# Quantised values transposed as float32, subtile by subtile, between a tile's down and LoRA products

## Chip, core and metric

One core of a Trainium2 chip runs the whole program. The metric is the device time of one execution in microseconds.

## What is computed

x has 64 x 32 = 2048 tokens of 512 values. Layer 0 (a long convolution per head and an FFN with 1792 hidden columns) and layer 1 (an FFN with 1376 hidden columns and a LoRA of rank 16 chosen per batch row) are followed by a quantised linear layer. The change touches the end of layer 1 only:

```python
z  = lora_add(act @ W_down.T, act, A_down, B_down)        # 2048 x 512
zn = z * rsqrt(mean(z*z, -1) + 1e-5)
scale = 127.0 / clip(max(abs(zn), -1), 1e-5)
q  = clip(round(zn * scale), -128, 127)                   # integers
y  = (q / scale) @ ternary(W).T + b
out = x + z + gelu(y)
```

## The kernel before

The tokens are worked on in four tiles (t = 0 to 3) of 512, each of four subtiles of 128 tokens. Float32 products are made of three products of split values each (a high and a low part; `mm3`, lines 140 to 142). In the last chunk of layer 1 each engine has its own program in a fixed order, written out by hand, and semaphores hold the order between them.

TensorE (lines 786 to 858), for tile t: `ahead(t + 1)` makes the gate and up products of the next tile (banks `ps_gu`), and between them, from tile 2 on, `x_rows` (line 762), sixteen transposes that bring x of an older tile into `ps_d`. Then `lora_hidden` (bank `ps_t`), `down` (into `ps_d`), and a batch of twelve LoRA products into the same bank group (line 850; `ps_d` from `gu_hi` and `h_hi` in the trace), which waits for `r_tdl`, the masked LoRA values split by ACT and DVE (`h_lo`, line 1474).

DVE's `finish(t)` (line 1417) then reads `ps_d`: z into `z_new` (`zf`, 1424), the maximum of each row (1429), x added to z (1432), and `factors` (1403 to 1409). ACT squares (`statistics`, 1022) and later scales (`scaled`, 1036) in place; adding and taking away MAGIC = 3 * 2^22 rounds to integers. DVE's `clip` (1415) for tile t - 1 comes in iteration t, after h_lo of the LoRA values, h_lo of the next tile, the LoRA rows and a weight split, and before `finish(t)`. ACT's `to_bf16` (1048) takes MAGIC away and writes bfloat16 into `qb`, four operations per tile, each behind its clip. TensorE's `quantised(t)` (772) transposes one half tile (eight 128 x 128 blocks, bfloat16) into each of two banks (`ps_gu[2]` and `ps_t`), and ACT's `keep_quantised` (1053) copies each bank to `q_t`. `products` (813) multiplies `q_t` with the ternary weights, one subtile s at a time (sixteen in all), DVE adds the bias (1441), ACT makes the gelu (1097), and GpSimd (566) or DVE (1449) adds it to z, which SyncE stores. GpSimd also makes the sums a_hi + a_lo for `x_rows` (547), three buffers ahead.

`quantised(0)` stands in `ahead(3)` after the gate products; `quantised(1)` before `x_rows(2)` in iteration 3; `quantised(2)` and `quantised(3)` behind the last tile's products. The order on ACT in iteration t is: h_hi of the LoRA values, h_hi of the next tile, LoRA rows, weight split, `to_bf16(t - 1)`, `bd_split(t + 1)`, then `statistics(t)` and `keep_quantised(t - 1)` (the other way round for t = 2), the next Silu, `scaled(t)`.

Of the kernel before, what the change touches and what calls it, by code (L numbers as in the profile page):

```python
# [15 lines left out]
P = 128  # L43
# [36 lines left out]
def build(nc, x_t, par, d_row, length, idx, w0, sc0, w1, tab_a, tab_l, tab_bd, wq, bias, rowbase, out):  # L80
    with ExitStack() as top:
# [36 lines left out]
        ident_b = sb("ident_b", [P, P], BF16)  # L118
# [19 lines left out]
        def mm3(pe, out_ap, st_hi, st_lo, mv_hi, mv_lo, start, stop, skip=False):  # L138
# [43 lines left out]
        e_b, e_cc, e_qm, e_wp, e_wm, e_wq, e_ss, e_am, e_rt, e_cl, e_qb, e_tp, e_qt = (sem(n) for n in (  # L182
            "e_b", "e_cc", "e_qm", "e_wp", "e_wm", "e_wq", "e_ss", "e_am", "e_rt", "e_cl", "e_qb", "e_tp", "e_qt"))
# [66 lines left out]
        qb = z_new[:].bitcast(BF16)[:, :, 4 * TT:6 * TT]  # L250
# [34 lines left out]
        q_bank = [ps_gu[2].bitcast(BF16), ps_t[:].bitcast(BF16)]  # L285
# [25 lines left out]
        with nc.Block() as block:  # L311
# [257 lines left out]
            def _(pe):  # L569
# [202 lines left out]
                def quantised(t):  # L772

                    pe.wait_ge(r_adl, RL + min(t + 3, NT))
                    pe.wait_ge(q_tev, RL + (t + 3, t + 3, NT + 1, NT + 1)[t])
                    for j in range(2):
                        if t:
                            pe.wait_ge(e_qt, 2 * t - 1 + j)
                        pe.wait_ge(e_qb, 4 * t + 2 * j + 2)
                        for n in range(2 * KB):  # L780
                            last = pe.transpose(q_bank[j][:, n * P:(n + 1) * P], qb[:, j, n * P:(n + 1) * P], ident_b[:])
                        last.then_inc(e_tp, 1)
# [3 lines left out]
                def ahead(t):  # L786
# [14 lines left out]
                    if t == 3:  # L801
                        quantised(0)
# [4 lines left out]
                    if t:  # L807
                        pe.wait_ge(r_adl, RL + t)
                        if t == 3:
                            pe.wait_ge(e_qt, 1)  # L810
                        transposes(ps_gu[2], 1, RL + t)

                def products(first, end):

                    for s in range(first, end):
                        t = s // 4
                        pe.wait_ge(e_qt, s // 2 + 1)
# [9 lines left out]
                for t in range(NT):  # L827
                    m = ML + t
                    if t + 1 < NT:
                        ahead(t + 1)  # L830
                    else:
                        quantised(1)
                        x_rows(2)
                    pe.wait_ge(r_adl, RL + t + 1)
                    if t >= 2:
                        pe.wait_ge(e_qt, 2 * t - 2)
# [7 lines left out]
                    down(1, CL, t, m)  # L844

# [8 lines left out]
                quantised(2)  # L854
# [6 lines left out]
            def _(act):  # L861
# [177 lines left out]
                def to_bf16(t):  # L1039

                    for i in range(4):
                        act.wait_ge(e_cl, 4 * t + i + 1)
                        if t == 0:
                            act.wait_ge(s_u[0], ML + 3)
                        else:
                            act.wait_ge(e_tp, 2 * t)
                        at = slice((i % 2) * L, (i % 2 + 1) * L)
                        act.activation(qb[:, i // 2, at], z_sub(i), ACT.Copy, bias=-MAGIC).then_inc(e_qb, 1)

                def keep_quantised(t):  # L1050
                    for j in range(2):
                        act.wait_ge(e_tp, 2 * t + j + 1)
                        act.activation(q_t[:, j, t], q_bank[j], ACT.Copy).then_inc(e_qt, 1)
# [13 lines left out]
                for t in range(NT):  # L1067
# [10 lines left out]
                    if t:  # L1078
                        to_bf16(t - 1)
                    if t + 1 < NT:  # L1080
                        bd_split(t + 1)
                    if t == 2:
                        keep_quantised(t - 1)
                    statistics(t)
                    if t in (1, 3):
                        keep_quantised(t - 1)
# [15 lines left out]
                to_bf16(3)  # L1102
# [5 lines left out]
            def _(dve):  # L1108
# [173 lines left out]
                dve.wait_ge(s_id, 2)  # L1282
                dve.tensor_copy(ident_b[:], ident_f[:]).then_inc(s_id, 1)
# [133 lines left out]
                def finish(t):  # L1417

                    dve.wait_ge(q_bd, t + 1)
                    if t:  # L1420
                        dve.wait_ge(e_qb, 4 * t)
# [135 lines left out]
```

## Time and profile before

| | us |
|---|---|
| median of 3 runs | 1183.92 (1183.47 to 1184.62) |
| span of the profiled execution | 1183.3 |
| TensorE busy | 1100.2 |
| DVE busy | 541.0 |
| ACT busy | 306.6 |
| GpSimd busy | 139.0 |

The profiled execution is given by its span, from the first to the last instruction; the runs' times are 0.6 us longer at the median. Busy times are those of one execution. A matmul's duration overlaps that of the next, so the distance between starts tells how fast TensorE goes. The stretch in question is the last 110 us. The last chunk's LoRA batches start at 1080.62, 1102.20, 1123.67 and 1141.99 us.

### The profile page before, as it was taken

What the parts mean: (1) busy time and instruction counts of PE and PEld (TensorE: products, weight loads), DVE (VectorE), ACT (ScalarE), POOL (GpSimd) and SP (SyncE); (2) the same over time, 40 slices, a digit from 0 to 9 for tenths busy, and PEclk for the clock granted to TensorE, in tenths of its full rate; (3) what the DMA queues carried; (4) which work ended last, traced back from release to release, by engine and by line L of the source; (5) the groups of instructions that cost most, each with busy time, mean ns of one, the idle gap of its engine ahead of it and who ended that gap; (6) DMA issues with size and microseconds to landing.
All of it is one profiled execution on the core that took longest, in us unless ns stands there. A gap on an engine that the chain in (4) does not pass through costs nothing.

```text
span 1183.3 us, 13353 instructions
## 1 busy us (share of the span) xinstructions
PE 1100.2 (93%) x5306; PEld 900.6 (76%) x5306; DVE 541.0 (46%) x652; ACT 306.6 (26%) x486; POOL 139.0 (12%) x184
## 2 busy tenths in 40 slices
PE   0689999999999999999999999999999999997774
PEld 0467778888888888888888888888888888886651
DVE  6423534444334344444564334343353343456876
ACT  1222222121211212122342122221222221123665
POOL 7300000000000000000031010100101001013425
PEclk9989999999999999999989999999999999998987
DMA  5322301010010101011041012112102111022103
GB/s 203 127 71 71 106 1 54 1 45 9 0 53 0 53 0 53 0 33 56 14 147 55 27 54 80 42 38 80 53 27 93 40 68 65 27 87 91 46 1 142
DMA packets 19213, 65.42 MB, mean 55 GB/s; under 512 B 3922, under 2 KB 4210, under 8 KB 18930
## 3 DMA queue, kind: packets, MB, share of 16 engines
q1 hardware_dynamic: 13554, 39.88, 9.3%
q0 software_dynamic: 5632, 25.17, 6.7%
q8 instruction: 18, 0.29, 0.1%
q14 instruction: 9, 0.07, 0.0%
HBM read 60.76 MB, written 4.28 MB: 55 GB/s over the span
## 4 chain that ended last, share of the span: by engine, by line
PE 88%; DVE 4%; POOL 3%; issue 2%; ACT 2%; DMA 1%; DVEq 0%; POOLq 0%; ACTq 0%
PE ps_gu L141 18%; PE ps_gu L140 18%; PE ps_gu L142 17%; PE ps_d L140 8%; PE ps_d L141 8%; PE ps_d L142 8%; PE ps_t L599 3%; PE ps_gu L599 3%; PE ps_t L140 1%; PE ps_t L142 1%; PE ps_t L141 1%; POOL sm L412 1%; PE ps_gu L822 1%; DVE h_lo L1474 1%; PE ps_t L713 1%
## 5 line engine op out<-in xcount | busy, mean ns | idle before, releaser
L140 PE MATMUL ps_gu<-a_hi,gu_hi 128*128 128x512 f32 x800 | 318.7, 398 | 3.2 <-DVE a_lo L1213 3.2
L141 PE MATMUL ps_gu<-a_lo,gu_hi 128*128 128x512 f32 x800 | 317.8, 397 | 0.0
L142 PE MATMUL ps_gu<-a_hi,gu_lo 128*128 128x512 f32 x800 | 315.9, 395 | 0.0
L140 PEld LDWEIGHTS ps_gu<-a_hi,gu_hi 128*128 128x128 f32 x800 | 152.6, 191 | 36.3 <-DVE a_lo L1213 3.4
L142 PEld LDWEIGHTS ps_gu<-a_hi,gu_lo 128*128 128x128 f32 x800 | 151.3, 189 | 34.8
L141 PEld LDWEIGHTS ps_gu<-a_lo,gu_hi 128*128 128x128 f32 x800 | 151.9, 190 | 30.7
L1328 DVE TENSOR_TENSOR s_act<-s_act,ps_gu 128x512 f32<-128x512 f32 x44 | 30.2, 687 | 193.7 <-PE ps_gu L142 193.4
L1235 DVE TENSOR_TENSOR s_act<-s_act,ps_gu 128x512 f32<-128x512 f32 x56 | 38.5, 687 | 168.2 <-PE ps_gu L142 168.2
L308 POOL DMA_INDIRECT lr_raw<-in_tab_l,rows x48 | 45.9, 956 | 367.7 <-PE ps_t L713 347.2
L140 PE MATMUL ps_d<-h_hi,dn_hi 128*128 128x512 f32 x224 | 87.8, 392 | 0.0
L141 PE MATMUL ps_d<-h_lo,dn_hi 128*128 128x512 f32 x224 | 87.5, 391 | 0.0
L142 PE MATMUL ps_d<-h_hi,dn_lo 128*128 128x512 f32 x224 | 87.4, 390 | 0.0
L894 ACT ACTIVATE s_act<-ps_gu 128x512 f32<-128x512 f32 x56 | 33.5, 597 | 174.9 <-PE ps_gu L142 174.9
L1274 DVE TENSOR_TENSOR acc<-acc,ps_d 128x2048 f32<-128x2048 f32 x24 | 54.9, 2287 | 49.7 <-PE ps_d L142 49.5
L898 ACT ACTIVATE h_hi<-s_act 128x512 fp32r<-128x512 f32 x56 | 35.4, 632 | 159.8 <-DVE s_act L1235 159.8
L308 POOL DMA_INDIRECT ar_raw<-in_tab_a,rows x8 | 8.1, 1018 | 552.8 <-PE ps_d L142 484.5
L957 ACT ACTIVATE s_act<-ps_gu 128x512 f32<-128x512 f32 x44 | 26.3, 598 | 176.8 <-PE ps_gu L142 176.8
L140 PE MATMUL ps_d<-dn_hi,h_hi 128*128 128x512 f32 x176 | 68.8, 391 | 0.2 <-DVE acc L1432 0.2
L141 PE MATMUL ps_d<-dn_lo,h_hi 128*128 128x512 f32 x176 | 68.7, 391 | 0.0
L142 PE MATMUL ps_d<-dn_hi,h_lo 128*128 128x512 f32 x176 | 68.5, 389 | 0.0
L963 ACT ACTIVATE h_hi<-s_act 128x512 fp32r<-128x512 f32 x44 | 27.8, 632 | 151.7 <-DVE s_act L1328 150.3
L1374 DVE TENSOR_TENSOR acc<-acc,ps_d 128x2048 f32<-128x2048 f32 x20 | 45.8, 2288 | 36.3 <-PE ps_d L142 36.3
(219 smaller groups left out, 1634.6 us busy)
## 6 DMA issues: line engine op xcount, KB each, us to landing
raw<-in_w SPq DMA_DIRECT2D x26, 768.0 KB, 5.7
toep<-krev SPq DMA_DIRECT2D x3, 2048.0 KB, 7.9
acc<-in_x_t SPq DMA_DIRECT2D x1, 4096.0 KB, 17.9
out<-acc SPq DMA_DIRECT2D x16, 256.0 KB, 2.0
toep<-krev SPq DMA_DIRECT2D x2, 1024.0 KB, 7.3
w_all<-in_wq SPq DMA_DIRECT2D x1, 1024.0 KB, 10.4
raw<-in_wq SPq DMA_DIRECT2D x4, 256.0 KB, 4.3
lr_raw<-in_tab_l,rows POOLq DMA_INDIRECT x48, 4.0
```

The costliest lines, as they stand in the source:

```text
L140: pe.matmul(out_ap, st_hi, mv_hi, start=start, stop=False, skip_group_check=skip)
L141: pe.matmul(out_ap, st_hi, mv_lo, start=False, stop=False, skip_group_check=skip)
L142: return pe.matmul(out_ap, st_lo, mv_hi, start=False, stop=stop, skip_group_check=skip)
L308: return pool.indirect_dma_start(out=dst, out_offset=None, in_=table, in_offset=bass.IndirectOffsetOnAxis(ap=group, axis=0))
L599: last = pe.matmul(bank[:, i, d:KB, :], toep[:, hh, L - P * (d + 1):L - P * d], acc4[:, 0:KB - d, :, t * HPT + hh], start=(d == 0), stop=True,
L894: act.activation(s_act[:, f], ps_gu[G_BANK[f]], ACT.Silu).then_inc(s_silu[f], 1)
L898: act.activation(h_hi[:, f], s_act[:, f], ACT.Copy).then_inc(s_hh[f], 1)
L963: act.activation(h_hi[:, f], s_act[:, f], ACT.Copy).then_inc(s_hh[f], 1)
L1235: dve.tensor_tensor(s_act[:, f], s_act[:, f], ps_gu[U_BANK[f]], ALU.mult).then_inc(s_mul[f], 1)
L1274: dve.tensor_tensor(acc_tile[t], acc_tile[t], ps_d[:].rearrange("p k (b h) -> p k b h", h=HPT), ALU.add).then_inc(s_ev, 1)
L1328: dve.tensor_tensor(s_act[:, f], s_act[:, f], ps_gu[U_BANK[f]], ALU.mult).then_inc(s_mul[f], 1)
L1374: dve.tensor_tensor(zt, zt, ps_d[:], ALU.add).then_inc(s_ev, 1)
```

## The change

The quantised values are no longer converted to bfloat16 by ACT before the transposes. TensorE transposes the clipped float32 values of one subtile (four blocks) into one bank, alternating between the two banks, and the copy from PSUM to `q_t` takes MAGIC away and writes bfloat16. `to_bf16`, its buffer `qb`, its semaphore and the bfloat16 identity are gone. `quantised(t - 1)` now stands in iteration t between `down` and the LoRA products, and `keep_quantised(t - 1)` where `to_bf16(t - 1)` stood.

```diff
-        q_bank = [ps_gu[2].bitcast(BF16), ps_t[:].bitcast(BF16)]
+        q_bank = [ps_gu[2], ps_t[:]]
                 def quantised(t):
                     pe.wait_ge(r_adl, RL + min(t + 3, NT))
-                    pe.wait_ge(q_tev, RL + (t + 3, t + 3, NT + 1, NT + 1)[t])
-                    for j in range(2):
-                        if t:
-                            pe.wait_ge(e_qt, 2 * t - 1 + j)
-                        pe.wait_ge(e_qb, 4 * t + 2 * j + 2)
-                        for n in range(2 * KB):
-                            last = pe.transpose(q_bank[j][:, n * P:(n + 1) * P], qb[:, j, n * P:(n + 1) * P], ident_b[:])
+                    pe.wait_ge(q_tev, RL + min(t + 3, NT + 1))
+                    for i in range(4):
+                        s = 4 * t + i
+                        if s >= 2:
+                            pe.wait_ge(e_qt, s - 1)
+                        pe.wait_ge(e_cl, s + 1)
+                        for k in range(KB):
+                            at = (i % 2) * L + k * P
+                            last = pe.transpose(q_bank[i % 2][:, k * P:(k + 1) * P], zf[:, i // 2, at:at + P], ident_f[:])
                         last.then_inc(e_tp, 1)
...
-                    if t == 3:
-                        quantised(0)
...
                         if t == 3:
-                            pe.wait_ge(e_qt, 1)
+                            pe.wait_ge(e_qt, 3)
...
-                        quantised(1)
                         x_rows(2)
...
                     down(1, CL, t, m)
+                    if t:
+                        quantised(t - 1)
...
                 products(2, 3)
-                quantised(2)
                 x_rows(3)
                 products(3, 7)
                 quantised(3)
                 products(7, NSUB)
...
-                def to_bf16(t):
-                    for i in range(4):
-                        act.wait_ge(e_cl, 4 * t + i + 1)
...
+                def keep_quantised(t):
+                    for i in range(4):
+                        act.wait_ge(e_tp, 4 * t + i + 1)
+                        at = slice((i % 2) * L, (i % 2 + 1) * L)
+                        act.activation(q_t[:, i // 2, t, at], q_bank[i % 2], ACT.Copy, bias=-MAGIC).then_inc(e_qt, 1)
...
                     if t:
-                        to_bf16(t - 1)
+                        keep_quantised(t - 1)
...
-                    if t == 2:
-                        keep_quantised(t - 1)
                     statistics(t)
-                    if t in (1, 3):
-                        keep_quantised(t - 1)
...
-                dve.tensor_copy(ident_b[:], ident_f[:]).then_inc(s_id, 1)
...
                     if t:
-                        dve.wait_ge(e_qb, 4 * t)
+                        dve.wait_ge(e_tp, 4 * t)
```

The waits of `products` and `lora_hidden` on `e_qt` are renumbered, since it now counts subtiles.

## Rows read from the trace of the kernel before

**Rows 1.** The page's first part: busy time, share of the span and instructions.
```profile
PE 1100.2 (93%) x5306; PEld 900.6 (76%) x5306; DVE 541.0 (46%) x652; ACT 306.6 (26%) x486; POOL 139.0 (12%) x184
```

**Rows 2.** Waits from 1074 us on: who waited for whom, total us, times, longest.
```profile
PE ps_d L140 <- DVE h_lo L1474: 11.3, 4, 3.9
```

**Rows 3.** Chain that ended last, 1100 to 1124 us: start us, us, what.
```profile
1113.02 0.67 PE ps_d L769 x4
...
1116.12 3.05 DVE am L1404
```

**Rows 4.** Timeline around tile 1's batch: start us, us, engine, line, operation, [idle <-releaser].
```profile
1102.20 0.74 PE L140 MATMUL ps_d<-gu_hi,h_hi 128*128 128x512 f32 x1 [3.87 <-DVE h_lo L1474]
1104.05 2.19 ACT L1048 ACTIVATE z_new<-z_new 128x512 bf16<-128x512 f32 x4 [2.47 <-DVE z_new L1415]
1106.84 2.29 DVE L1424 TENSOR_TENSOR z_new<-acc,ps_d 128x2048 f32<-128x2048 f32 x1 [1.82 <-PE ps_d L142]
1110.10 0.62 PE L781 MATMUL ps_gu<-ident_b,z_new 128*128 128x128 bf16 x8
1111.01 0.61 PE L769 MATMUL ps_d<-ident_f,dn_f 128*128 128x128 f32 x4
1111.45 0.60 PE L769 MATMUL ps_d<-ident_f,raw 128*128 128x128 f32 x4
1113.02 0.65 PE L769 MATMUL ps_d<-ident_f,dn_f 128*128 128x128 f32 x4 [0.53 <-POOL dn_f L547]
```

**Rows 5.** Timeline around tile 2's batch.
```profile
1123.67 0.80 PE L140 MATMUL ps_d<-gu_hi,h_hi 128*128 128x512 f32 x1 [2.86 <-DVE h_lo L1474]
1124.92 2.19 ACT L1048 ACTIVATE z_new<-z_new 128x512 bf16<-128x512 f32 x4 [1.24 <-DVE z_new L1415]
1129.19 2.29 DVE L1424 TENSOR_TENSOR z_new<-acc,ps_d 128x2048 f32<-128x2048 f32 x1 [3.30 <-PE ps_d L142]
1131.54 0.66 PE L769 MATMUL ps_d<-ident_f,raw 128*128 128x128 f32 x4 [1.21 <-DVE z_new L1424]
```

**Rows 6.** Timeline around tile 3's batch.
```profile
1141.99 0.50 PE L140 MATMUL ps_d<-gu_hi,h_hi 128*128 128x512 f32 x1 [1.86 <-DVE h_lo L1474]
1142.30 2.19 ACT L1048 ACTIVATE z_new<-z_new 128x512 bf16<-128x512 f32 x4 [1.09 <-DVE z_new L1415]
1146.45 2.29 DVE L1424 TENSOR_TENSOR z_new<-acc,ps_d 128x2048 f32<-128x2048 f32 x1 [1.86 <-PE ps_d L142]
```

**Rows 7.** Stretches: length, busy us (instructions) by engine, granted clock PEclk, DMA.
```profile
1102.20:1105.60 3.40, 3.40 (x8) 2.75 (x9) 2.82 (x7) 1.55 (x3) 0.00 (x0) 0.51 0.00 0
1123.70:1129.00 5.30, 5.30 (x13) 3.86 (x14) 2.19 (x6) 2.19 (x4) 0.00 (x0) 0.50 0.00 0
1129.70:1133.00 3.30, 2.10 (x24) 1.75 (x21) 3.30 (x3) 3.30 (x6) 0.72 (x1) 1.00 0.00 0
1133.00:1136.40 3.40, 2.67 (x18) 1.84 (x18) 3.40 (x2) 3.18 (x8) 3.40 (x4) 1.00 0.00 0
1159.20:1163.70 4.50, 4.50 (x11) 1.57 (x12) 2.15 (x4) 3.58 (x7) 2.65 (x3) 0.50 0.31 117
```

**Rows 8.** The same chain: one product at either clock (duration up to the next).
```profile
1103.36 0.43 PE ps_d L142
...
1106.81 0.23 PE ps_gu L140
```

**Rows 9.** Timeline of ACT: a Silu from PSUM.
```profile
1116.48 0.60 ACT L957 ACTIVATE s_act<-ps_gu 128x512 f32<-128x512 f32 x1
```

**Rows 10.** Timeline of the tail, all engines.
```profile
1151.57 1.00 ACT L1053 ACTIVATE q_t<-ps_gu 128x1024 bf16<-128x1024 bf16 x1
...
1153.97 0.16 DVE L1404 TENSOR_TENSOR am<-am,ra 128x4 f32<-128x4 f32 x1
...
1155.34 2.54 ACT L1036 ACTIVATE z_new<-z_new,cc 128x512 f32<-128x512 f32 x4
...
1166.46 2.86 ACT L1097 ACTIVATE gb<-yb 128x512 f32<-128x512 f32 x5
```

More of the change, by code:

```diff
@@ L117, in build @@
         rows = sb("rows", [P, NG], I32)
-        ident_b = sb("ident_b", [P, P], BF16)
         ones = sb("ones", [P, P])
@@ L179, in build @@
         q_td, q_tev = sem("q_td"), sem("q_tev")
-        e_b, e_cc, e_qm, e_wp, e_wm, e_wq, e_ss, e_am, e_rt, e_cl, e_qb, e_tp, e_qt = (sem(n) for n in (
-            "e_b", "e_cc", "e_qm", "e_wp", "e_wm", "e_wq", "e_ss", "e_am", "e_rt", "e_cl", "e_qb", "e_tp", "e_qt"))
+        e_b, e_cc, e_qm, e_wp, e_wm, e_wq, e_ss, e_am, e_rt, e_cl, e_tp, e_qt = (sem(n) for n in (
+            "e_b", "e_cc", "e_qm", "e_wp", "e_wm", "e_wq", "e_ss", "e_am", "e_rt", "e_cl", "e_tp", "e_qt"))
         e_w = [sem(f"e_w{i}") for i in range(2)]
@@ L249, in build @@
         zf = z_new[:, :, 0:2 * TT]
-        qb = z_new[:].bitcast(BF16)[:, :, 4 * TT:6 * TT]
         with ExitStack() as last_stage:
@@ L816, in products @@
                         t = s // 4
-                        pe.wait_ge(e_qt, s // 2 + 1)
+                        pe.wait_ge(e_qt, s + 1)
                         if s >= 2:
@@ L835, in _ @@
                     if t >= 2:
-                        pe.wait_ge(e_qt, 2 * t - 2)
+                        pe.wait_ge(e_qt, 4 * t - 4)
                     pe.wait_ge(q_tev, RL + t + 1)
@@ L1037, in scaled @@
                                        bias=MAGIC).then_inc(e_qm, 1)
-                def to_bf16(t):
+                def keep_quantised(t):
                     for i in range(4):
-                        act.wait_ge(e_cl, 4 * t + i + 1)
[L1043 to L1046, printed above, removed]
-                        at = slice((i % 2) * L, (i % 2 + 1) * L)
[L1048 to L1053, printed above, removed]
+                        act.wait_ge(e_tp, 4 * t + i + 1)
+                        at = slice((i % 2) * L, (i % 2 + 1) * L)
+                        act.activation(q_t[:, i // 2, t, at], q_bank[i % 2], ACT.Copy, bias=-MAGIC).then_inc(e_qt, 1)
                 def tile_rows(t):
@@ L1101, in _ @@
                 gelu(1, YD)
-                to_bf16(3)
                 gelu(YD, 5)
@@ L1280, in chunk @@
                                                   ALU.subtract).then_inc(s_wld[f], 1)
-                dve.wait_ge(s_id, 2)
-                dve.tensor_copy(ident_b[:], ident_f[:]).then_inc(s_id, 1)
                 masked(0)
```

## The prediction

> **What bounds the kernel now.** I read the page first: TensorE is busy in 93% of the span [rows 1]. The change touches only the last 110 us, so the question is where TensorE waits there. The waits from 1074 us on give it: the longest total is that of the LoRA products for the DVE subtraction h_lo, 11.3 us in four waits [rows 2]. After TensorE's down products of a tile, the masked LoRA values go DVE, ACT, DVE before the twelve LoRA products can start. Then I followed the chain of waits between two of these batches. For tile 2 it reads: last x transposes on TensorE, the DVE add, the factors (one operation of 3.05 us, stalled beside GpSimd's sums), the scaling and h_hi on ACT, h_lo on DVE, LoRA products [rows 3]. It starts again when a batch ends: the DVE addition into z_new begins at 1106.84, 1129.19 and 1146.45, right behind the batches of tiles 1, 2 and 3 [rows 4 to 6]. So whatever delays a batch of LoRA products delays the next tile and the end, one for one; whatever shortens TensorE's work elsewhere counts only where TensorE or something released by it ends the wait.
>
> Last, the granted clock: in the stretches after TensorE's pauses it is 0.50 to 0.51, the 1.2 GHz level, for 3.4 us behind the restart at 1102.20, for 4.5 us at the last products, and for 5.3 us and more behind the one at 1123.67 (it is 1.00 again from 1129.70, 6.0 us after the restart) [rows 7]. A 512-column product then issues every 0.43 us, at 2.4 GHz every 0.23 us [rows 8].
>
> **The change part by part.** Once per tile (three times ahead of a LoRA batch, once near the end):
>
> *Part 1, the wait moved in front of the LoRA products.* In the new order TensorE's queue has the 16 transposes of tile t-1 between the down products and the LoRA products of tile t. The first of them needs the first clipped subtile. DVE clips behind h_lo, the next tile's h_lo, the LoRA rows and a weight split, and the diff leaves DVE's order alone. The moment of release is on record: the removed ACT conversion waited for the same clip and started at 1104.05, 1124.92 and 1142.30; the LoRA batches started at 1102.20, 1123.67 and 1141.99 [rows 4 to 6]. The sum of the differences is 1.85 + 1.25 + 0.31 = 3.4 us. Queued behind the waiting transposes are only the LoRA products, and for them waits DVE's z_new addition, that is, the chain.
>
> *Part 2, the transposes and their copies.* float32 transposes come at 0.45 us for four (1111.01 to 1111.45, by the x rows); sixteen in bfloat16 take 0.91 (1110.10 to 1111.01) [rows 4]. The consumer of four starts 0.69 us after the first: the 0.67 of the chain at 1113.02 and a hand-over [rows 3]. A copy of 128x512 float32 from PSUM is not in the trace with bfloat16 output; the nearest rows are the Silu from PSUM to float32, 0.60 us [rows 9], and the removed copy of twice as many bfloat16 values, 1.00 us [rows 10]; between 0.50 and 0.63 (a conversion from SBUF, [rows 4], is four in 2.19 us), I take 0.60. There are two banks, so subtile 2 waits for the copy of 0, and 3 for that of 1. At 2.4 GHz: 0.69 to the first copy, 0.60 and 0.60 for two copies in a row on ACT, 0.05 hand-over, 0.45 to issue the last four: 2.4 us from the first transpose to the first LoRA product; the last copy is covered by the products. At 1.2 GHz TensorE itself is the longer side: four times twice 0.45, 3.6 us. In the pauses of tiles 1 and 2 TensorE has stood still for 3.9 and 2.9 us and longer now, and the clock was down when it resumed [rows 7], so I take 3.6 there. In tile 3 the pause is 1.9 us and the batch behind it began at full clock (its first product 0.50 us, against 0.74 and 0.80 in tiles 1 and 2 [rows 4 to 6]), so 2.4 there. Sum 9.6 us; bounds 7.2 (all fast) and 10.8 (all slow).
>
> *Part 3, the LoRA batches themselves.* Start of a batch to the DVE addition behind it: 4.64, 5.52, 4.46 us, together 14.6 [rows 4 to 6]. All fast it would be 12 x 0.23 + 0.2 = 3.0, all slow 12 x 0.43 + 0.2 = 5.4. The recovery of the clock, 3.5 to 6 us after a restart, is now spent largely on the transposes: 0 to 2.4 us of it are left, and each slow microsecond costs 0.47 of what it does. I take 3.5, 3.5 and 3.1, together 10.1: 4.5 us back. Bounds: 9.0 and 16.2.
>
> Here a rule speaks against that term. The rows show transposes alone at full clock: from 1129.70 to 1133.00 TensorE had 24 instructions, all transposes, with the granted clock at 1.00, and it stayed at 1.00 in the 3.4 us that followed [rows 7]. The Trainium skill, page "TensorE: Matmul & The Clock Gate", Part 4: PE-mode transpose, says that transposes do not count as a busy TensorE for the clock. By that rule the new transposes would not bring the clock back, which is the first rival below. By these rows the rule does not hold here.
>
> *Part 4, what is taken away on TensorE.* The bfloat16 transposes of tile 0 stood between the gate products and the x rows, on the chain of tile 2: 1110.10 to 1111.01, 0.9 us back [rows 4]. Those of tile 1 were followed by 1.21 us of waiting for DVE's z_new [rows 5], those of tile 2 by a shorter wait for the same: worth nothing, since the z_new addition is next. If it came 1.2 us earlier they would cost.
>
> *Part 5, ACT.* It loses four conversions per tile (2.19 us) and two copies of 1.0 us, and gains four of 0.60. In tiles 1 and 2 the removed copies stood ahead of waits for DVE (ACT waited again at the next clip and at the scaling), so 0. In tile 3 they were on the chain: two of 1.0 us from 1151.57, then the gelu table and one gelu, then the scaling at 1155.34 [rows 10]. Without them ACT is ready 1.9 us earlier, and the factors are late next; four short operations behind the one at 1153.97 they are complete at about 1154.8: at most 0.6 gained. But gelu 0 then ends at about 1153.5 (1155.4 less 1.9) and releases GpSimd's addition, of some 1.3 us, just ahead of DVE's multiplication at 1153.97 [rows 10], which has the form of the one stalled for 3.05 us beside GpSimd [rows 3]. It would end near 1155.0 and the scaling begin near 1155.6: +0.3. Bounds -0.6 and +0.4. The last tile's conversions stood between gelus 2 and 3 on ACT, which later waited for TensorE's transposes anyway, so they give nothing.
>
> *Part 6, the last tile's transposes.* On TensorE 2.4 us in place of 0.9, and the copies end about 0.6 us later, with the five gelus at 1166.46 and GpSimd's six additions behind them [rows 10]. The products behind them come 1.5 later; DVE's waits for them absorb some. I take +1.0; bounds 0 and +1.6.
>
> The removed DVE cast of the identity at the start (0.2 us) is one short operation 1.1 ms ahead and counts nothing.
>
> **Sum.** 3.4 + 9.6 - 4.5 - 0.9 + 0.3 + 1.0 = +8.9 us. The profiled span is 1183.3 us, the median of the runs 1183.9, so 0.6 us lie around the span: 1183.3 + 8.9 + 0.6 = 1192.8 us. All low bounds: 3.4 + 7.2 - 5.6 - 0.9 - 0.6 = +3.5 (1187.4). All high: 3.4 + 10.8 + 1.6 - 0.9 + 2.0 = +16.9 (1200.8).
>
> **The rivals.** *The clock stays down.* If the transposes with their short gaps don't bring it back, all rings take 3.6 and all batches 5.4 us: 3.4 + 10.8 + 1.6 - 0.9 + 1.3 = +16.2, 1200.1 us. Against it stands the stretch of transposes at 1.00 [rows 7]; for it, that tile 2's batch ran slow for 5.3 us though TensorE never paused in it. Chance 0.12. The skill's rule named above is this case.
>
> *The clock is up throughout.* If the restart by the first transposes falls late in a slow stretch, rings take 2.4 and batches 3.0: +3.5 to +5, about 1188.5 us. Against it: in tile 1 the slow stretch began with the restart. Chance 0.12.
>
> *A GpSimd stall falls away as well.* The 3.05 us operation in tile 2's factors [rows 3] gives back 2.9 us if the sums shift against it. Against it: x rows and sums release each other, so both move together. With the short case above about +1.5: 1185.5 us, within 0.2% of before, which is about what a measurement of this kernel can tell from no change. Chance 0.05.
>
> *The other side: the transposes fill TensorE's pause.* Between down and LoRA products TensorE stands still for 3.9, 2.9 and 1.9 us. If the clips were done by then, transposes would run there for nothing and keep the clock up: no part 1 or 2, batches 3.0 each (-5.6), -0.9, +1.3: -5.2, 1178.7 us. It decides from where the first clip ends 2.4 us before h_lo; it ends 1.85, 1.25 and 0.31 us after the batch's start instead. Chance 0.03.
>
> **How the numbers follow.** The forecast has 0.68. Slower by over 0.2%: 0.68 + 0.12 + 0.12 = 0.92; within 0.2% 0.05; faster 0.03. The range goes from the low sum (1187.4) to the high one (1200.8); it leaves out only the last two rivals and unlisted mishaps.
>
> **What would show it.** Right: TensorE's wait before the transposes is released by the DVE clip; its LoRA products start 2.4 to 3.6 us behind the first transpose; the batches take 3.0 to 4 us up to DVE's addition; the starts of the z_new additions move by about 4.3, then 6.2, then 7.6 us (parts 1 to 4, tile by tile); ACT goes from statistics to gelu without copies. Wrong: transposes starting before h_lo ends; granted clock 0.5 through whole batches; a copy from PSUM well off 0.60; the x rows after tile 1's batch not 0.9 us closer to it; or more than 2 us of difference from the end of tile 3's batch to the end.

## The result, and the profile after

| | before | after |
|---|---|---|
| median of the runs (us) | 1184.03 (1183.47 to 1184.62, 4 runs) | 1195.56 (1194.11 to 1198.19, 4 runs) |
| span of the profiled execution (us) | 1183.3 | 1193.8 |

The ratio is 1.0099 with an interval of 1.0084 to 1.0113: the changed kernel is 1% slower, and 11.5 us in the medians stand against a forecast of 8.9. ACT and DVE do less, and the whole takes longer. The first part of its page, beside [rows 1] (columns: engine, busy us, share of the span, instructions):

```profile
PE 1104.5 (93%) x5303; PEld 904.0 (76%) x5306; DVE 540.0 (45%) x651; ACT 300.4 (25%) x478; POOL 138.9 (12%) x184
```

ACT has lost 6.2 us of busy time and DVE 1.0, and neither helped the end. The waits from 1074 us on, to be read against [rows 2] (engine, operation, line, who was waited for: total us, times, longest):

```profile
DVE z_new L1379 <- PE ps_d L114: 16.9, 3, 6.4
...
PE ps_gu L754 <- DVE z_new L1370: 12.3, 3, 5.8
```

In tiles 1 to 3 TensorE's wait for h_lo has become a wait of the first transposes for a clipped subtile (12.3 us in three), and DVE's addition into z_new now waits 16.9 us for the batch. The lines of code are some 27 to 45 lower than before: transposes L754, products L112 to L114, clip L1370, addition L1379, copy L1015. Tile 1, the stretch that answers to [rows 4], in the timelines of DVE, TensorE and ACT (start us, duration, engine, line, operation, [idle before <-releaser]):

```profile
1097.94 4.40 DVE L1429 TENSOR_TENSOR h_lo<-s_act,h_hi 128x512 fp32r<-128x512 f32 x1 [0.70 <-ACT h_hi L1033]
1102.26 0.68 DVE L1287 TENSOR_TENSOR h_lo<-s_act,h_hi 128x512 fp32r<-128x512 f32 x1
1102.86 0.41 DVE L1293 TENSOR_TENSOR ad_lo<-ps_gu,ad_hi 128x256 fp32r<-128x256 f32 x1
1103.20 0.67 DVE L1339 TENSOR_TENSOR b_lo<-lr_raw,b_hi 128x512 fp32r<-128x512 f32 x1
1103.80 1.42 DVE L1370 TENSOR_SCALAR z_new<-z_new 128x512 f32<-128x512 f32 x4
...
1104.35 1.09 PE L754 MATMUL ps_gu<-ident_f,z_new 128*128 128x128 f32 x4 [5.82 <-DVE z_new L1370]
1105.23 1.06 PE L754 MATMUL ps_t<-ident_f,z_new 128*128 128x128 f32 x4
...
1107.75 0.77 PE L112 MATMUL ps_d<-gu_hi,h_hi 128*128 128x512 f32 x1
...
1105.48 0.60 ACT L1015 ACTIVATE q_t<-ps_gu 128x512 bf16<-128x512 f32 x1 [3.22 <-PE ps_gu L754]
...
1111.63 2.29 DVE L1379 TENSOR_TENSOR z_new<-acc,ps_d 128x2048 f32<-128x2048 f32 x1 [6.42 <-PE ps_d L114]
```

This is the loss (the lines are grouped by engine). The LoRA products could have begun when h_lo ended (1102.3), but the clips stand behind three more DVE operations. The transposes wait for the first clip, and the products for the transposes (3.40 us). One of those three operations, the one into ad_lo, is a release of its own: it reads the bank `ps_gu[2]`, the first that the transposes write, and the kernel makes them wait for it (`r_adl`). It ends at 1103.27, 0.95 us ahead of the first clip. So earlier clips alone could not have brought the transposes forward by more than that in this tile. The same in tile 2 and tile 3:

```profile
1128.87 0.63 PE L754 MATMUL ps_gu<-ident_f,z_new 128*128 128x128 f32 x4 [4.19 <-DVE z_new L1370]
1129.34 0.60 PE L754 MATMUL ps_t<-ident_f,z_new 128*128 128x128 f32 x4
1130.19 1.12 PE L754 MATMUL ps_gu<-ident_f,z_new 128*128 128x128 f32 x4 [0.25 <-ACT q_t L1015]
...
1131.81 0.78 PE L112 MATMUL ps_d<-gu_hi,h_hi 128*128 128x512 f32 x1
...
1148.82 0.63 PE L754 MATMUL ps_gu<-ident_f,z_new 128*128 128x128 f32 x4 [2.30 <-DVE z_new L1370]
```

And the stretches with their clock, beside [rows 7] (from:to, length, busy us and instructions of PE, PEld, DVE, ACT, POOL, then the granted clock):

```profile
1104.40:1107.70 3.30, 3.30 (x16) 2.92 (x17) 0.81 (x3) 1.62 (x3) 0.00 (x0) 0.50 0.00 0
1107.80:1109.20 1.40, 1.40 (x6) 1.11 (x5) 0.00 (x0) 0.67 (x2) 0.00 (x0) 0.50 0.00 0
1109.30:1111.40 2.10, 2.10 (x10) 1.71 (x9) 0.00 (x0) 0.00 (x0) 0.00 (x0) 0.94 0.00 0
1130.00:1133.20 3.20, 3.01 (x11) 2.77 (x12) 0.00 (x0) 1.82 (x4) 0.00 (x0) 0.50 0.00 0
```

In tile 1 the transposes ran at 0.50, the 1.2 GHz level, and the clock was back some 1.5 us after the products began. In tile 2 the first eight transposes ran fast (0.63 and 0.60 for four) and the clock fell inside the ring (1.12 for the third four). The ring is the sixteen transposes of a tile and their copies, taking turns in two banks.

### The profile page after: what moved, and what is told of

Read it like the earlier page. It is cut to its first block, busy times and chain, and to the rows that moved or that the text cites. A ratio compares the mean times of both kernels' runs of the same rounds, so it can differ in the third digit from the quotient of the medians.

```text
span 1193.8 us, 13333 instructions
## 1 busy us (share of the span) xinstructions
PE 1104.5 (93%) x5303; PEld 904.0 (76%) x5306; DVE 540.0 (45%) x651; ACT 300.4 (25%) x478; POOL 138.9 (12%) x184
## 3 DMA queue, kind: packets, MB, share of 16 engines
HBM read 60.76 MB, written 4.28 MB: 54 GB/s over the span
## 4 chain that ended last, share of the span: by engine, by line
PE 88%; DVE 4%; POOL 3%; issue 3%; DMA 1%; ACT 1%; POOLq 0%; DVEq 0%; ACTq 0%
PE ps_gu L113 17%; PE ps_gu L112 17%; PE ps_gu L114 17%; PE ps_d L112 8%; PE ps_d L113 8%; PE ps_d L114 8%; PE ps_t L570 3%; PE ps_gu L570 3%; PE ps_t L112 1%; PE ps_t L114 1%; PE ps_t L113 1%; POOL sm L383 1%; PE ps_gu L793 1%; PE ps_t L684 1%; POOL sm L380 1%
## 5 line engine op out<-in xcount | busy, mean ns | idle before, releaser
L112 PE MATMUL ps_gu<-a_hi,gu_hi 128*128 128x512 f32 x800 | 319.2, 399 | 3.2 <-DVE a_lo L1170 3.2
L114 PE MATMUL ps_gu<-a_hi,gu_lo 128*128 128x512 f32 x800 | 315.9, 395 | 0.0
L112 PEld LDWEIGHTS ps_gu<-a_hi,gu_hi 128*128 128x128 f32 x800 | 152.5, 191 | 36.4 <-DVE a_lo L1170 3.4
L114 PEld LDWEIGHTS ps_gu<-a_hi,gu_lo 128*128 128x128 f32 x800 | 151.8, 190 | 35.0
L112 PE MATMUL ps_d<-h_hi,dn_hi 128*128 128x512 f32 x224 | 87.8, 392 | 0.0
L114 PE MATMUL ps_d<-h_hi,dn_lo 128*128 128x512 f32 x224 | 87.4, 390 | 0.0
L112 PE MATMUL ps_d<-dn_hi,h_hi 128*128 128x512 f32 x176 | 68.8, 391 | 0.2 <-DVE acc L1387 0.2
L114 PE MATMUL ps_d<-dn_hi,h_lo 128*128 128x512 f32 x176 | 68.5, 389 | 0.0
```

The costliest lines, as they stand in the source:

```text
L112: pe.matmul(out_ap, st_hi, mv_hi, start=start, stop=False, skip_group_check=skip)
L114: return pe.matmul(out_ap, st_lo, mv_hi, start=False, stop=stop, skip_group_check=skip)
```

## The experiments

The theory after reading the result: *the place costs*. The transposes stand between h_lo and the LoRA products, on the chain, and their release is late; the form (float32, copy as conversion) costs little. The rivals: *the form costs* (twice the bytes through PSUM, twice the copies), *the wait is all* (only the late clips matter), and *GpSimd's sums are the root* (they stall DVE, and so everything behind it). All ratios are to the kernel before on the same chip. A fourth kernel, the new form in the old place, was not run, so what float32 transposes cost there is open. Differences between two edited kernels are taken between their ratios, 0.1% being 1.2 us.

### Place or form

First, after with the transposes moved behind the LoRA products, all else kept:

```diff
                     down(1, CL, t, m)
-                    if t:
-                        quantised(t - 1)
...
                     last.then_inc(q_bd, 1)
+                    if t:
+                        quantised(t - 1)
```

> The changed kernel with one move on TensorE: the LoRA products of a tile stand ahead of the transposes of the tile before, not behind them. Theory (the place costs, by the wait for the clips and the ring of transposes and copies ahead of the LoRA products): the LoRA batches start right behind h_lo again, which gives back 3.7 us; DVE's z_new addition then waits for the transposes behind the batch (2.4 to 2.9 us per tile, all clips done), and the batches run slow again (+2.8 us). Sum about -3.5 us against the changed kernel: 1192 us. Rival (the form costs, float32 transposes and copies from PSUM, wherever they stand): within 1 us of the changed kernel, 1195.5 us. Rival (the wait was all of it): 1186 us or less.

Measured: 1190.6 us, ratio 1.0067 (1.0047 to 1.0086), about 3.8 us under the change as it was, near the 3.5 of the theory; by the two intervals it can be 1 to 7 us. The profiled execution, of 1187.03 us, is the fastest of its four. TensorE and DVE in tile 1, and TensorE in tile 2:

```profile
1100.60 0.79 PE L112 MATMUL ps_d<-gu_hi,h_hi 128*128 128x512 f32 x1 [3.88 <-DVE h_lo L1429]
...
1105.46 0.63 PE L114 MATMUL ps_d<-gu_hi,h_lo 128*128 128x512 f32 x1
1105.89 0.89 PE L754 MATMUL ps_gu<-ident_f,z_new 128*128 128x128 f32 x4
...
1108.72 2.29 DVE L1379 TENSOR_TENSOR z_new<-acc,ps_d 128x2048 f32<-128x2048 f32 x1 [5.29 <-PE ps_t L754]
...
1124.59 0.50 PE L112 MATMUL ps_d<-gu_hi,h_hi 128*128 128x512 f32 x1 [2.88 <-DVE h_lo L1429]
...
1127.49 0.60 PE L754 MATMUL ps_gu<-ident_f,z_new 128*128 128x128 f32 x4
```

The late clip is now covered by the products. In tile 1 all twelve products run at the low clock (1100.60 to 1105.89), in tile 2 all twelve at full clock (2.90 us), which becomes important below. The addition into z_new overwrites what the transposes read, so it still waits, for PE ps_t L754. So this order gives back about a third of the loss; the ring stays on the chain as long as it stands anywhere between the clips and that addition.

Second, the other half: before's own form (conversion on ACT, bfloat16 transposes, two large copies) in the new place.

```diff
                     down(1, CL, t, m)
+                    if t:
+                        quantised(t - 1)
...
                     if t:
                         to_bf16(t - 1)
+                        keep_quantised(t - 1)
```

(The three old calls on either engine are taken out.)

> The kernel before with the new place alone: conversions to bfloat16 by ACT and half-tile bfloat16 transposes as before, but for tile t-1 between down and LoRA products of tile t, the copies straight behind the conversions. Theory (place): four conversions of 0.55 us follow the clips, so TensorE waits some 2.2 us from the first release and transposes for 0.5 to 0.9 us behind it: the LoRA batches start 2.7 to 3.2 us behind the release, as with float32 (3.4, 2.9, 2.6). The tail keeps its cheaper transposes (-1.0). 1194 us, at least 9 us over the kernel before. Rival (form): the cost stays with float32, so this one is within 3 us of the kernel before, 1187 us at most.

Measured: 1195.41 us, ratio 1.0107 (1.0089 to 1.0125), against 1.0099 (1.0084 to 1.0113) for the change. The new form in the new place is no slower than the old form there, and the old form in the new place is 12.6 us slower by the ratio than in its own. The rival of the form falls. Its ring is shorter, its release later, since conversions stand ahead of it:

```profile
1105.54 1.01 PE L781 MATMUL ps_gu<-ident_b,z_new 128*128 128x128 bf16 x8 [7.02 <-ACT z_new L1046]
1106.49 1.03 PE L781 MATMUL ps_t<-ident_b,z_new 128*128 128x128 bf16 x8
1107.28 0.78 PE L140 MATMUL ps_d<-gu_hi,h_hi 128*128 128x512 f32 x1
```

### How much is the ring, how much the wait

After with `range(0, KB, 2 if t < 3 else 1)` in place of `range(KB)`: half of the transposes of tiles 0 to 2 are left out.

> The changed kernel with two of the four transposes of each subtile left out in tiles 0 to 2 (half of the quantised values is not transposed; waits and copies stay). Theory (at the low clock TensorE is the longer side of the ring, and what the ring loses in slow time the batch behind it gains): first transpose to first LoRA product 2.4, 2.0 and 2.0 us (3.40, 2.94 and 2.63 before), so 2.5 us less; batches up to the z_new addition longer by 0.47 of that, 1.2 us: -1.4 us, 1194.1 us. Rival (transposes have no bearing on the clock): the batches keep their length, -2.5 us. Rival (ACT's copies set the ring): the ring keeps its length, no change.

Measured: 1191.38 us, ratio 1.0081 (1.0053 to 1.0108). The rings took 2.18, 1.92 and 1.79 us, together 3.1 less than after's, but the batches behind them 3.84, 4.28 and 4.61, together 0.9 more: by this reading the low clock that the transposes no longer absorb falls on the products. Net -2.2. This is between the expectations, and the interval holds both; it decides nothing. The two profiles show the trade between ring and batch, but 0.9 us is less than the clock moves a batch from one execution to another (below).

Then the wait: after with the four clips ahead of h_lo on DVE, in tiles 0 and 1 other PSUM banks for the transposes (with the waits that guard them), so that the operation into ad_lo no longer holds them, and ACT's copies ahead of its weight split.

```diff
+                    if t:
+                        clip(t - 1, range(4))
                     dve.wait_ge(r_tdh, t + 1)
...
-                    else:
-                        clip(t - 1, range(4))
...
+                    if t:
+                        keep_quantised(t - 1)
                     if t + 2 < NT:
                         b_split_last(t + 2)
-                    if t:
-                        keep_quantised(t - 1)
...
-        q_bank = [ps_gu[2], ps_t[:]]
+        q_banks = [[ps_gu[0], ps_gu[1]]] * 2 + [[ps_gu[2], ps_t[:]]] * 2
```

> The changed kernel with TensorE's pause really filled: DVE clips tile t-1 ahead of h_lo, ACT's copies stand ahead of the weight split, and the transposes of tiles 0 and 1 go into the banks of gate and up, which are free there. Theory: in tile 1 the transposes run while TensorE waited anyway and the batch starts as in the kernel before, at 1102 us; in tile 2 about 1.1 us later than before, in tile 3 about 0.9 us later (second half of the ring behind h_hi on ACT); 0.9 us back ahead of the x rows, 1.3 us more in the tail, and 0 to 5.6 us back from batches at full clock: between 1180 and 1186 us, so at least 9 us off the changed kernel. Rival (transposes don't keep TensorE's clock up): granted clock 0.5 through the batches of tiles 1 and 2, and 1186 us or more. Rival (form): over 1192 us.

Measured: 1184.13 us, ratio 1.0014 (1.0003 to 1.0024). Nearly the whole loss is gone, with the transposes in the same place. Clips, banks and copies moved together, and no run parts them; "early clips" below means all three. Tile 1, on DVE, TensorE and GpSimd:

```profile
1096.74 5.59 DVE L1376 TENSOR_SCALAR z_new<-z_new 128x512 f32<-128x512 f32 x4
1102.26 0.68 DVE L1437 TENSOR_TENSOR h_lo<-s_act,h_hi 128x512 fp32r<-128x512 f32 x1
...
1101.72 2.92 PE L758 MATMUL ps_gu<-ident_f,z_new 128*128 128x128 f32 x12 [3.16 <-DVE z_new L1376]
...
1097.66 1.28 POOL L518 TENSOR_TENSOR dn_f<-a_hi,a_lo 128x512 f32<-128x512 f32 x1
1098.90 1.26 POOL L518 TENSOR_TENSOR raw<-a_hi,a_lo 128x512 f32<-128x512 f32 x1
1100.12 1.25 POOL L518 TENSOR_TENSOR dn_f<-a_hi,a_lo 128x512 f32<-128x512 f32 x1
```

The four clips, 1.42 us elsewhere, took 5.59 beside three sums of GpSimd. So even here TensorE waited 3.16 us in tile 1. In tile 2 it waited 1.62, in tile 3 not at all, and those batches took 3.05 us, all at full clock. The Trainium skill, page "SBUF — State Buffer", section "Who interferes with whom", says that a DVE operation in a two-port mode, which `tensor_scalar` can enter, and a GpSimd operation block each other on the shared port pair for the whole of one instruction, and that `tensor_tensor` with both inputs in SBUF contends with a GpSimd operation that reads SBUF. Both rows agree that DVE stands still (5.59 here, h_lo's 4.40 in after), but each lasts through three sums and not one.

### GpSimd's sums as the root

If the stall of h_lo is what makes TensorE pause, take the sums away from it. Before, and then after, and then the early clips, each with GpSimd's additions released only when the LoRA products of a tile are done:

```diff
+                        if s == 4:
+                            pool.wait_ge(q_bd, 2)
+                        if s == 8:
+                            pool.wait_ge(q_bd, 3)
```

(and s = 2, 6, 10 released by `r_bdl` 2, 3, 4.)

> The kernel before with one thing moved: GpSimd's sums for the x rows wait for moments at which DVE has nothing with two SBUF operands on the chain (sums 0 and 1 behind the ternary weights, 2, 6 and 10 behind the split of the LoRA down rows, 4 and 8 behind the LoRA products). Theory (the pause that the change wants to fill is itself a stall of DVE behind GpSimd): h_lo of tile 0 takes 0.7 instead of 3.2 us, of tile 1 0.7 instead of 4.4, the factors of tile 2 lose 2.9 us; part of it is lost again where the sums now meet the split or come late for the x rows: 3 to 9 us off the kernel before, about 6. Rival (other waits, such as TensorE's own queue, are next at once): within 1 us of the kernel before.

> The changed kernel with the same move of GpSimd's sums. Theory: h_lo of tile 1 ends 3.7 us earlier, but the clips stay behind a weight split that waits for a transfer (landed at 1101 us in the kernel before), so the first transpose comes only 1.3 us earlier and the wait ahead of the LoRA products grows from 1.9 to over 4 us in tile 1; tile 2's factors give back 2.9 us. 3 to 5 us off the changed kernel, and 12 us or more over the kernel before with the same move. Rival (the stalls and the change's cost are independent): the same gain as in the kernel before, and the distance of 10.5 us to it stays.

> The early clips (clips ahead of h_lo, transposes of tiles 0 and 1 into the banks of gate and up) with the same move of GpSimd's sums. In the run with early clips alone the four clips of tile 1 took 5.59 us, the second one stalled beside GpSimd's sums. Theory: the clips now take 1.4 us, the ring runs at full clock from 1098 us and the LoRA products of tile 1 start by 1101 us (1104.3 without the move); 3 to 6 us off the run with early clips alone, 1179 us, but 2 to 4 us over the kernel before with the same move, since three rings of 2.4 us are only partly covered. Rival (early clips cover the transposes fully): no more than 1 us over the kernel before with the same move.

Measured: 1185.63 (ratio 1.0016, 1.0004 to 1.0028), 1196.06 (1.0107, 1.0078 to 1.0136) and 1185.14 (1.0009, 0.9997 to 1.0021). None gained: the theories' gains (6 us for the first, 3 to 5 and 3 to 6 for the others) were all wrong. The stall went as meant, and came back as other waits. DVE and TensorE of the first:

```profile
1090.35 1.12 PE L779 MATMUL ps_d<-ident_f,raw 128*128 128x128 f32 x4 [1.84 <-POOL raw L557]
...
1101.07 0.69 DVE L1484 TENSOR_TENSOR h_lo<-s_act,h_hi 128x512 fp32r<-128x512 f32 x1 [0.70 <-ACT h_hi L1081]
...
1101.81 0.50 PE L140 MATMUL ps_d<-gu_hi,h_hi 128*128 128x512 f32 x1 [0.15 <-DVE h_lo L1484]
```

h_lo takes 0.69, not 4.4, TensorE does not pause, the clock stays up. But h_lo *starts* at 1101.07, 3.3 us later than the 1097.7 or so of before: the x rows ahead of it waited 1.84 us for a sum, and so DVE's addition into acc behind them came 1.5 us late. From one z_new addition to the next took 25.27 us against 21.67. The sums are needed at a time, and gating them all behind the batch is too late. Between the first two kernels the distance stayed at 10.4 us. So the change's cost does not come from the sums; the rival of the second run was right in this, though not in the gain that it expected of both.

### Placing the sums

Before with the sums where neither h_lo nor the factors run: the first two after tile 1's LoRA rows, numbers 4 and 8 behind h_lo, 5 and 9 behind the clips; the ternary steps ahead of the weight split in tile 0; and the last tile's scaling ahead of the first gelus on ACT.

```diff
+                        if s in (4, 8):
+                            pool.wait_ge(r_tdl, s // 4 + 1)
+                        if s == 5:
+                            pool.wait_ge(e_cl, 4)
+                        if s == 9:
+                            pool.wait_ge(e_cl, 8)
...
-                gelu(0, 1)
                 scaled(3)
+                gelu(0, 1)
```

> The kernel before (bfloat16 transposes in their old places) with GpSimd's sums placed by what the last runs showed: sums 0 and 1 ahead of the last gather, while DVE is idle; 4 and 8 behind h_lo; 5 and 9 behind the clips, beside DVE's z_new addition; the ternary weights ahead of the weight split; the scaling of tile 3 ahead of the first gelu. Theory (later sums gave nothing because the x rows then came late and stood ahead of the up products): h_lo takes 0.7 us in tiles 0 and 1, the factors of tile 2 lose 2.9 us, and the x rows are not late: 2 us off in tile 0, 2.8 in tile 1, 2 to 3 in tile 2, about 1 in the tail: 6 us off the kernel before, 1178 us. Rival (any move of the sums is paid back): within 1 us of the kernel before.

Then the early clips, and the change itself, with the same placing (5 and 9 released by `q_bd`):

> The early clips (float32 transposes in the pause, tiles 0 and 1 in the banks of gate and up) with the same placing of sums, ternary weights and scaling. Theory: the ring runs in the pause at full clock (2.4 to 2.6 us), the LoRA products start 2 to 2.5 us behind the end of the down products instead of at once, but no transposes stand ahead of the x rows (-0.9) and the batches stay at full clock; within 2 us of the tuned kernel before, on either side: 1176 to 1180 us. Rival (transposes in float32 between down and LoRA products always cost): 4 us or more over the tuned kernel before.

> The changed kernel with the placing of sums, ternary weights and scaling that gave 0.9926 with the old transposes and 0.9927 with the early clips; the clips stay where the change left them, behind the weight split, and the transposes in the change's banks. It differs from the run with early clips (1174.9 us) only by the place of clips and copies and the banks of tiles 0 and 1. Theory (what the change costs is the wait for the late clips, not the transposes between down and LoRA products): h_lo ends 3.7 us earlier in tile 1 but the clips only 1.3 to 3 us, so the wait ahead of the ring grows to 4 us or more in tile 1 and 1.3 us stay in tile 2; the LoRA products start 3 us (tile 1), 2 us (tile 2) and 0.5 us (tile 3) later than with early clips, partly at the low clock: 5 to 8 us over the run with early clips, 1181 us. Rival (the gain came from the sums alone, early clips are worth nothing): within 2 us of 1175.

Measured:

| | median (us) | ratio to before |
|---|---|---|
| before, sums placed | 1175.7 (5 runs) | 0.9926 (0.9912 to 0.9939) |
| early clips, sums placed | 1174.85 (5 runs) | 0.9927 (0.9913 to 0.994) |
| after, sums placed | 1187.71 (9 runs) | 1.0033 (1.0023 to 1.0043) |

The first two beat both kernels and are equal to each other. The 8.8 us that before gained by the ratio (6 were expected) come from all three moves together; the scaling alone brought no difference that could be told (next section), and sums and ternary steps were not parted. With early clips the new form and the new place cost nothing against this old form, and gain nothing. With clips, banks and copies as the change has them the place costs 1.06%, 12.5 us, more than the 8 us at most that I had expected. DVE and TensorE in tile 1, with the clips early:

```profile
1093.61 1.48 DVE L1385 TENSOR_SCALAR z_new<-z_new 128x512 f32<-128x512 f32 x4
1095.01 0.68 DVE L1446 TENSOR_TENSOR h_lo<-s_act,h_hi 128x512 fp32r<-128x512 f32 x1
...
1094.83 1.03 PE L767 MATMUL ps_gu<-ident_f,z_new 128*128 128x128 f32 x8
...
1097.42 0.47 PE L112 MATMUL ps_d<-gu_hi,h_hi 128*128 128x512 f32 x1
```

and with the clips where the change has them:

```profile
1094.97 0.69 DVE L1438 TENSOR_TENSOR h_lo<-s_act,h_hi 128x512 fp32r<-128x512 f32 x1 [0.76 <-ACT h_hi L1042]
1096.24 1.38 DVE L1296 TENSOR_TENSOR h_lo<-s_act,h_hi 128x512 fp32r<-128x512 f32 x1 [0.58 <-ACT h_hi L943]
1097.54 0.41 DVE L1302 TENSOR_TENSOR ad_lo<-ps_gu,ad_hi 128x256 fp32r<-128x256 f32 x1
1099.33 0.69 DVE L1348 TENSOR_TENSOR b_lo<-lr_raw,b_hi 128x512 fp32r<-128x512 f32 x1 [1.38 <-ACT b_hi L986]
1099.94 1.42 DVE L1379 TENSOR_SCALAR z_new<-z_new 128x512 f32<-128x512 f32 x4
...
1100.51 1.09 PE L763 MATMUL ps_gu<-ident_f,z_new 128*128 128x128 f32 x4 [5.01 <-DVE z_new L1379]
...
1103.73 0.48 PE L112 MATMUL ps_d<-gu_hi,h_hi 128*128 128x512 f32 x1
```

h_lo starts at the same time in both, 1095.0. Behind it TensorE's wait for the late clips is 5.01 us here and 10.1 in the three tiles (5.01, 2.87, 2.25), the rings 8.9 against 7.65 us and the batches 10.97 against 9.14: together 13.2 of the 14.1 us by which the spans differ; 0.5 lies ahead of tile 1. The stall of h_lo is not to blame: it took 0.69 us. Ahead of the clip stand two waits for ACT (0.58 and 1.38 us), 0.7 us by which the next tile's h_lo is stretched beside a GpSimd sum (1.38 against 0.68), and a b_lo that nothing in this tile needs. The bank was free when ad_lo was done (1097.95), 2.4 us ahead of the first clip, so in this tile the clips were the later of the two releases by far.

In before the weight split and the LoRA rows standing ahead of the clips cost nothing: DVE's addition into z_new, which must wait until ACT has read the clipped values, waits longer for the batch. With placed sums this is no longer so. There the batch of tile 1 was done by 1098.7, and the addition came 3.6 us later, behind clips and conversions:

```profile
1102.32 2.29 DVE L1433 TENSOR_TENSOR z_new<-acc,ps_d 128x2048 f32<-128x2048 f32 x1 [1.32 <-ACT z_new L1057]
```

So the two kernels that came out equal are not equal in their clips: the old form had them late. Before with placed sums and early clips was not run, and it might be faster than both.

### The tail

> The changed kernel with ACT's scaling of tile 3 ahead of the first gelu (in the changed kernel the gelu stands first and releases GpSimd's addition, and DVE's multiplication in the factors took 1.00 us against 0.16). Theory: the multiplication takes 0.16 us again and the scaling starts about 0.9 us earlier, with the gelu table loaded while ACT waits for clips: up to 0.9 us off the changed kernel in the tail, too little for the times to tell, but seen from the z_new addition of tile 3 to the scaling: 8.3 us instead of 9.16. Rival (the factors are late for another reason): 9.1 us as before.

> The kernel before with only ACT's scaling of tile 3 ahead of the first gelu. In the changed kernel this swap took 2.3 us off the stretch from the z_new addition of tile 3 to the end in the profile (38.2 to 35.9 us), and the ratio to the kernel before went from 1.0099 to 1.0068. Theory (the gelu with its table held up scaling and clips, and the products behind them): in the kernel before ACT is ready 1.9 us later than in the changed one, because of the two copies, so the swap gives 0.6 us at the scaling and some more in the products behind it: 1 to 2 us off. Rival (the gain was the undone collision with GpSimd, which the kernel before does not have): no change.

The swap of `gelu(0, 1)` and `scaled(3)` alone gave 1191.57 us on after (ratio 1.0068, 1.0045 to 1.0091; some 3.7 us under the change, where 0.9 at most was expected) and 1182.71 on before (0.9994, 0.9982 to 1.0006), which is no difference that 11 executions can show, where 1 to 2 us were expected. DVE's short operation of the factors, in after and then with the swap:

```profile
1163.16 1.00 DVE L1359 TENSOR_TENSOR am<-am,ra 128x4 f32<-128x4 f32 x1
```

```profile
1162.53 0.16 DVE L1359 TENSOR_TENSOR am<-am,ra 128x4 f32<-128x4 f32 x1
```

In after the swap removes a stall beside a GpSimd addition. Its profile, from the last z_new addition: the scaling comes 0.8 us sooner and the end 2.3 us sooner (35.9 against 38.2). That the rest comes from the clock of the products behind it (twelve in 4.14 against 5.28 us) is a reading of these two profiles alone. Ahead of the swap, where both kernels are the same, the three batches took 10.7 us in its profile and 11.9 in that of after, so part of the 3.7 us may be the clock of the executions and not the swap.

## Why the prediction held, and where it did not

The number (1192.8, range 1187.4 to 1200.8) and the sign held. By its steps:

| step | forecast (us) | measured (us) |
|---|---|---|
| part 1, late clips | +3.4 | +3.7 |
| part 2, the rings | +9.6 | +9.0 (3.40, 2.94, 2.63) |
| part 3, the batches | -4.5 | -2.8 (3.88, 3.79, 4.19 against the 14.6 of before) |
| part 4, transposes taken away | -0.9 | -0.9 |
| part 5, ACT and the factors | +0.3 | +0.3 |
| part 6, last tile | +1.0 | +1.0 |
| earlier shift | 0 | +0.2 |
| span | +8.9 | +10.5 |
| around the span | 0.6 | 1.8 |

*Part 1* is right in kind and size. That the release of the transposes is the decisive condition came out stronger than I put it. After and the run with early clips, and the same pair with placed sums, differ in when clips, banks and copies are ready, by 10 and 12.5 us. The second lock, the bank behind ad_lo, was not in my prediction; in tiles 1 and 2 of after it opens only 0.95 and 0.3 us ahead of the first clip. My rival "the transposes fill TensorE's pause" was the right mechanism; only this kernel doesn't meet its condition, so its 0.03 was fair. Its -5 us was too much even where the condition is met: +1.7 by the ratio without the placed sums (the stall moved from h_lo to the clips), nothing with them, against an old form whose clips are late.

*Part 2* had the right ends, 2.4 and 3.6, and the wrong picture in tile 2. I took the clock to be down when TensorE resumes after a pause. It was so in tile 1. In tiles 2 and 3 it resumed fast and fell inside the ring. So tile 2 took 2.94, not 3.6, and tile 3 2.63, not 2.4. The copy took the 0.60 forecast.

*Part 3* is the mis-sized term, by 1.7 us, most of it in tile 3: I gave its ring and batch nearly the full clock (3.1 for the batch), since the first product of before's batch ran fast (0.50). The clock fell inside the ring:

```profile
1150.40:1153.60 3.20, 3.20 (x13) 2.75 (x12) 0.59 (x1) 1.36 (x3) 0.00 (x0) 0.52 0.02 5
```

The batch took 4.19, 1.1 over my 3.1, and DVE's addition into z_new came 9.2 us later than in before, where I had given 7.6 as the sign (in tiles 1 and 2 it was 4.8 and 6.4 against 4.3 and 6.2). Before had shown the same. Its batch took 4.46 us [rows 6], which is not a fast one, and the clock fell inside it:

```profile
1142.00:1143.20 1.20, 1.20 (x5) 1.02 (x6) 1.20 (x5) 0.90 (x2) 0.00 (x0) 1.00 0.00 0
1143.30:1146.60 3.30, 3.30 (x9) 2.11 (x8) 1.44 (x3) 1.19 (x3) 0.00 (x0) 0.50 0.00 0
```

The deeper fault is that I took the clock behind a pause as fixed by the pause, and the 14.6 us of before as a constant. Behind 2.86 us of pause the batch of tile 2 ran slow in before (5.52 us up to DVE's addition); behind 2.88 us it ran at full clock, 2.90 us, with the LoRA products first. The run of before with only the scaling swapped has the same work up to the end of tile 3's batch. In its profile tile 2's products took 2.86 us behind a pause of 2.84, and the three batches 4.65, 3.55 and 3.07 us, together 11.3. Set against that execution, part 3 would have given nothing back. So much of this credit belongs to the execution of before that was profiled, one of its slower ones, and not to the change; that the medians differ by 11.5 us and not by 8.9 fits this, but it rests on single profiles. The half-transposes run goes the way of the trade (rings -3.1, batches +0.9), but the batches' part is smaller than this spread.

*Parts 4 to 6.* The addition into acc in tile 1 came 5.94 us behind that into z_new, 6.87 before. The removed transposes of tile 1 were worth nothing, as said: the x rows behind them now wait 2.38 us for DVE, where they waited 1.21. The multiplication of the factors took 1.00 us beside the GpSimd addition of 1162.87, which had been forecast with its partner and its price. From the scaling to the end 29.0 us against 27.96.

*Around the span.* I set the span of 1183.3 us beside the median of 1183.9 and read 0.6 us between them. They are different executions. In every execution for which both are known, 1.7 to 2.4 us lie around the span (after: 1195.56 with 1193.8). The profiled execution of before was thus 1.1 to 1.8 us slower than its median. Its mean granted clock was 0.980; of the later executions of the same kernel, those at 0.980 have spans of 1183.1 to 1183.6 us, those at 0.984 to 0.987 of 1178.1 to 1182.2. Of the 2.8 us by which after's median differs from the forecast, 1.6 is the span and 1.2 this term.

*The rival "the clock stays down"*, and with it the rule of the Trainium skill, page "TensorE: Matmul & The Clock Gate", Part 4: PE-mode transpose, that transposes do not count for the clock, did not hold here. In after with placed sums, TensorE did only transposes from 1100.51 to 1103.73 after a pause of 5.01 us (stretches, columns as above):

```profile
1100.50:1103.70 3.20, 3.19 (x16) 2.83 (x16) 0.86 (x3) 1.47 (x3) 0.00 (x0) 0.52 0.00 0
1103.80:1106.50 2.70, 2.70 (x14) 2.24 (x13) 0.00 (x0) 0.80 (x2) 0.00 (x0) 1.00 0.00 0
```

The clock was at 1.00 from the first product on, and the batch took 3.04 us. The clock came back while TensorE did nothing but transposes.

What stays open: what decides when the clock falls and comes back. In tile 1 of after, behind 5.82 us of pause, it took until 1109.3, 5 us after the transposes began, and in the kernel just shown 3.2 us; and nearly equal pauses gave batches at either clock. No run varied that alone.

## What to carry to other kernels

When work is moved onto an engine's queue ahead of the chain's next step, ask first what releases it on the other engines, its *input* and the *buffer* it writes, and move those releases along with it: here the place of four clips, their copies and two banks decided 10 to 12 us, the data type and the number of copies in the new place nothing measurable. Cost a stretch behind a pause at either clock, and look at more than one execution: here the same work behind nearly the same pause ran at the low clock in one and at full clock in another. A stalled operation is worth removing only by placing the work that stalls it in a gap that is there; delaying it past the moment when its own result is due gives it all back.

## What the runs showed of the hardware that I had not expected

- The granted clock need not be down when TensorE resumes after a pause: behind 4.19 us of idle time in after the first transposes came at 0.47 us for four (1128.87 to 1129.34), later ones at 0.91, and the clock was at 0.50 until 1133.2. The pause was over when the clock fell.
- The length of a pause did not fix the clock behind it: twelve products behind 2.86 us took 5.28 us (before, tile 2), behind 2.88 and 2.84 us 2.90 and 2.86.
- DVE did not get in between consecutive GpSimd sums: h_lo took 4.40 us and four clips 5.59 beside three of them of 1.25 to 1.28 us, though an undisturbed h_lo takes 0.69 and four clips 1.42.
- The clock came back to 1.00 while TensorE did only transposes (3.2 us of them in after with placed sums, 1100.51 to 1103.73).
